# Attention on one core: one pool of seven PSUM banks, maxima spread, output copy on ScalarE, last inputs loaded later

## The edit

Seven banks become one pool, given out by two tables: one for the first unit and one for the next thirteen. Scores, maxima and transposed maxima take the banks that the tables name, in a fixed order on TensorE; each waits for whoever held its bank before. Maxima are reduced in groups of one or two banks (ten groups in the first unit, twelve in the others) instead of eight pairs. The copy of a unit's output goes from VectorE to ScalarE; the reciprocal of a batch's sums is cut into four parts. Sixteen pairs of maxima, one more, lie between the last projections, with the last ones moved one place earlier. The inputs of batches 1 and 2 are loaded without waiting for the ones before, those of batch 3 behind the first stack, and the weights of the output projection and its bias behind them. Eight output tiles instead of seven lie between the last quads.

```diff
-LEAD = 30
-MT_AT = 8
-SLOTS = [e for m in range(ALL) for e in ([("max", m // TILES + 1)] if m % TILES == MT_AT and m < ALL - TILES else [])
-         + [("tile", m)]]
-RING = {slot: n % 3 for n, slot in enumerate(SLOTS)}
+LEAD = 2 * TILES
+WOVEN = UNITS * B - LEAD // TILES
+SCORE_BANK = ((6, 3, 6, 0, 2, 4, 3, 4, 0, 2, 2, 6, 3, 6, 5, 4),
+              (2, 4, 0, 1, 5, 6, 2, 6, 4, 0, 4, 1, 2, 4, 0, 6))
+MAX_BANK = ((1, 5, 6, 1, 2, 6, 5, 3, 0, 1, 4, 5, 1, 2, 0, 3),
+            (1, 5, 6, 2, 3, 4, 0, 1, 5, 3, 2, 6, 5, 3, 1, 5))
+MAX_PLACE = ((0, 1, 8, 2, 9, 10, 3, 4, 11, 12, 5, 13, 6, 14, 15, 7),
+             (8, 0, 9, 1, 2, 10, 3, 11, 12, 13, 4, 14, 5, 15, 6, 7))
+MAX_GROUP = (((0, 1), (1, 2), (3, 2), (5, 2), (7, 1), (8, 2), (10, 2), (12, 2), (14, 1), (15, 1)),
+             ((0, 1), (1, 2), (3, 1), (4, 2), (6, 2), (8, 1), (9, 1), (10, 1), (11, 2), (13, 1), (14, 1), (15, 1)))
+ROWS_BANK = (0, 1)
+ROWS_AT = (6, 9)
+LAST_BANK = (0, 6, 5)
+OUT_BANK = (2, 3, 4, 1)
+UNIT = ("SSSMSMMSSTMSMSSMMMSMMMMSSSMMMMSSS",
+        "SMSSMMSMMMSSSMMMSSMTMSSMSMSMMSSSM")
...
+def of_unit(u):
+    return min(u, 1)
+def score_bank(m):
+    return SCORE_BANK[of_unit(m // TILES)][m % TILES] if m < WOVEN * TILES else LAST_BANK[m % 3]
+def max_place(n):
+    if n >= LEAD:
+        return MAX_PLACE[of_unit((n - LEAD) // TILES)][n % TILES]
+    t, j = n % TILES // G, n % G
+    return TILES // 2 * (1 - j % 2) + T * (j // 2) + t
+def max_bank(n):
+    if n >= LEAD:
+        return MAX_BANK[of_unit((n - LEAD) // TILES)][n % TILES]
+    return 2 + 2 * (n % G // 2) + 1 - n % 2
...
+def turns():
+    order = [("max", n) for n in range(LEAD)]
+    for u in range(WOVEN):
+        m, n = TILES * u, TILES * u + LEAD
+        for kind in UNIT[of_unit(u)]:
+            if kind == "S":
+                order.append(("score", m))
+                m += 1
+            elif kind == "M":
+                order.append(("max", n))
+                n += 1
+            else:
+                order.append(("rows", u + 1))
+    for m in range(WOVEN * TILES, ALL):
+        if m % TILES == ROWS_AT[1] and m < ALL - TILES:
+            order.append(("rows", m // TILES + 1))
+        if m % G == G - 1:
+            order.append(("out", m // G - WOVEN * T))
+        order.append(("score", m))
+    return order + [("out", n) for n in range(OUTS, T * B)]
+def bank_of(slot):
+    kind, n = slot
+    return {"score": score_bank, "max": max_bank, "rows": rows_bank, "out": lambda n: OUT_BANK[n % 4]}[kind](n)
+TURNS = turns()
+EARLIER = {slot: next((e for e in reversed(TURNS[:k]) if bank_of(e) == bank_of(slot)), None)
+           for k, slot in enumerate(TURNS)}
...
-        st_ps = [ps[:, k] for k in (0, 1, 7)]
-        mx_ps = [ps[:, 2 + 2 * k:4 + 2 * k] for k in range(2)]
-        pv_ps = ps[:, 6]
-        fc_ps = [ps[:, 2 + k, 0:DM] for k in range(4)]
-        mt_ps = [own[:, 0:P // 2].bitcast(BF16)[0:MROWS * G * T, :] for own in st_ps]
+        pv_ps = ps[:, 7]
+        fc_ps = [ps[:, k, 0:DM] for k in OUT_BANK]
+        mt_ps = [own[:, 0:P // 2].bitcast(BF16)[0:MROWS * G * T, :] for own in bank]
...
+        def wait_bank(eng, slot):
+            if EARLIER[slot] is None:
                 return
-            kind, k = SLOTS[n - 3]
-            if kind == "tile":
-                eng.wait_ge(s_exp, k + 1)
+            kind, n = EARLIER[slot]
+            if kind == "score":
+                eng.wait_ge(s_exp, n + 1)
+            elif kind == "max":
+                eng.wait_ge(s_red, max_group(n) + 1)
+            elif kind == "rows":
+                eng.wait_ge(s_mtev, n + 1)
             else:
-                eng.wait_ge(s_mtev, k + 1)
+                eng.wait_ge(s_fin, n + 1)
...
-            sp.dma_start(cin[:, 0:T], c_t[0]).then_inc(s_lc, DMA)
-            for n, w in (("k", wk), ("v", wv), ("fc", wfc)):
+            sp.dma_start(cin[:, 0:T], c_t[0]).then_inc(s_lc[0], DMA)
+            for n, w in (("k", wk), ("v", wv)):
                 sp.dma_start(w_sb[n][:, :, :], w.rearrange("(f p) n -> p f n", p=P)).then_inc(s_w, DMA)
-            sp.dma_start(bias[:, :], b_fc.partition_broadcast(P)).then_inc(s_w, DMA)
+            load_inputs(1)
             wait_alone(sp, "sp", s_ones, 1)
             for i in range(2):
                 first = SIDE * i + ROWS
                 sp.dma_start(ks[first:first + MROWS].rearrange("r g c t -> r (g c) t").bitcast(F32),
                              ones[bass.ts(i, MROWS), :].unsqueeze(1).to_broadcast([MROWS, UNITS * PAIRS, S]))\
                   .then_inc(s_full, DMA)
-            for i in range(1, B):
-                wait_alone(sp, "sp", s_lx, DMA * i)
-                wait_alone(sp, "sp", s_lc, DMA * i)
-                load_inputs(i)
+            load_inputs(2)
             write_parts(0)
             load_stacks(0, 0)
+            load_inputs(3)
+            sp.dma_start(w_sb["fc"][:, :, :], wfc.rearrange("(f p) n -> p f n", p=P)).then_inc(s_wfc, DMA)
+            sp.dma_start(bias[:, :], b_fc.partition_broadcast(P)).then_inc(s_wfc, DMA)
             load_stacks(0, 1)
...
+            def unit_output(u):
+                act.wait_ge(s_pv, T * (u + 1))
+                if u >= UNITS * LAST + 2:
+                    act.wait_ge(s_turn, u - UNITS * LAST - 1)
+                elif u >= 2:
+                    act.wait_ge(s_ow[u % 2], DMA * (u // 2))
+                nc.scalar.activation(o_sb[:, u % 2, :], pv_ps, ACT.Identity).then_inc(s_oev, 1)
...
-                nc.scalar.activation(probs[:, q % 4, m % G, :], st_ps[RING["tile", m]], ACT.Exp, scale=SCALE)\
+                nc.scalar.activation(probs[:, q % 4, m % G, :], bank[score_bank(m)], ACT.Exp, scale=SCALE)\
                   .then_inc(s_exp, 1)
+                if m % TILES == 5 and u:
+                    unit_output(u - 1)
...
+            def max_of(u, k):
+                first, size = MAX_GROUP[of_unit(u - LEAD // TILES)][k]
+                own = range(TILES * u + first, TILES * u + first + size)
+                low, high = min(max_bank(n) for n in own), max(max_bank(n) for n in own)
+                src = ps[:, low:high + 1]
+                low, high = min(max_place(n) for n in own), max(max_place(n) for n in own)
+                dst = neg_max[:, u % UNITS].rearrange("p i c t -> p (i c t)")[:, low:high + 1:max(high - low, 1)]
                 if k == 0 and u >= UNITS:
                     dve.wait_ge(s_mp, u - UNITS + 1)
-                dve.wait_ge(s_mx, p + 1)
-                nc.vector.tensor_reduce(neg_max[:, u % UNITS, :, h, t], mx_ps[p % 2], AX.X, ALU.max,
-                                        negate=True).then_inc(s_red, 1)
-
-            def unit_output(u):
-
-                dve.wait_ge(s_pv, T * (u + 1))
-                if 2 <= u < UNITS * LAST + 2:
-                    dve.wait_ge(s_ow[u % 2], DMA * (u // 2))
-                elif u == UNITS * LAST + 2:
-                    dve.wait_ge(s_turn, 1)
-                nc.vector.tensor_copy(o_sb[:, u % 2, :], pv_ps).then_inc(s_oev, 1)
-
-            def recip(b):
+                dve.wait_ge(s_mx, max_group(own[0]) + 1)
+                nc.vector.tensor_reduce(dst, src, AX.X, ALU.max, negate=True).then_inc(s_red, 1)
+            def recip(b, part):
+                own = slice(S // 8 // 4 * part, S // 8 // 4 * (part + 1))
                 dve.wait_ge(s_ds, DMA * UNITS * (b + 1))
-                nc.vector.reciprocal(recips[:, b, :], sums[:, b, :]).then_inc(s_rc, 1)
+                nc.vector.reciprocal(recips[:, b, own], sums[:, b, own]).then_inc(s_rc, 1)
...
-            for p in range(13, ALL // 2):
-                max_pair(p)
-                if p >= 6 * T and p % (2 * T) == 0:
-                    unit_output(p // (2 * T) - 3)
-                if p >= 2 * T * UNITS and p % (2 * T * UNITS) == 6 * T:
-                    recip(p // (2 * T * UNITS) - 1)
+            max_pair(14)
+            max_pair(15)
+            for u in range(LEAD // TILES, UNITS * B):
+                for k in range(len(MAX_GROUP[of_unit(u - LEAD // TILES)])):
+                    max_of(u, k)
+                    if u >= UNITS and u % UNITS == UNITS - 1 and k in (1, 3, 5, 7):
+                        recip(u // UNITS - 1, k // 2)
...
+            def unit(u):
+                def score(k):
+                    score_tile(TILES * u + k)
+                def maximum(k):
+                    max_tile(TILES * u + LEAD + k)
+                score(0)
+                maximum(0)
+                score(1)
+                score(2)
+                maximum(1)
+                maximum(2)
+                values_product(T * u - 1)
+                score(3)
+                maximum(3)
+                maximum(4)
+                maximum(5)
+                score(4)
+                score(5)
+                score(6)
+                maximum(6)
+                maximum(7)
+                maximum(8)
+                score(7)
+                score(8)
+                maximum(9)
+                values_product(T * u)
```

(108 more changed lines are left out.)

48 lines of the change are left out of this document (24 added, 24 removed).

## What the kernel has to compute

```python
qh = _split_heads(layer_norm(q, ln_q_g, ln_q_b) @ w_q.T)      # q = x
kh = _split_heads(layer_norm(k, ln_k_g, ln_k_b) @ w_k.T)      # k = v = ctx_1024
vh = _split_heads(layer_norm(v, ln_v_g, ln_v_b) @ w_v.T)
scores = jnp.einsum('bhqp,bhkp->bhqk', qh, kh) / jnp.sqrt(jnp.float32(P_S))
attn = jax.nn.softmax(scores, axis=-1)
ctx = jnp.einsum('bhqk,bhkp->bhqp', attn, vh)
ctx = ctx.transpose(0, 2, 1, 3).reshape(b, q_l, H_S)
out = ctx @ w_fc.T + b_fc
return q + out
```

## Baseline

| | before |
|---|---|
| time, median of three runs | 263.33 us (261.54 to 263.38) |
| the profiled execution: its time and its span | 261.33 us, 259.3 us |
| busy TensorE / VectorE / ScalarE / GpSimd | 246.4 / 212.6 / 172.8 / 45.6 us |
| granted TensorE clock, mean | 0.993 |

### Profiler output for the unedited kernel

The page is one execution under the profiler, slowest core; times in us unless marked ns, Lnnn a source line. Parts: engine busy times, 40 slices in busy tenths (PEclk is TensorE's granted clock), DMA queues, the critical chain, the costliest instruction groups (busy, mean ns, idle before and its releaser), DMA issues.

```text
span 259.3 us, 4111 instructions
## 1 busy us (share of the span) xinstructions
PE 246.4 (95%) x1319; PEld 110.5 (43%) x1320; DVE 212.6 (82%) x317; ACT 172.8 (67%) x332; POOL 45.6 (18%) x105
## 2 busy tenths in 40 slices
PE   7799969999999999999999999999999999999995
PEld 2347455364443434333333433333343433344464
DVE  5869768897778999999999899999999989943263
ACT  2365635347468787878778787877878787766610
POOL 2000000002020202206013221420615512204000
PEclk9999997999999999999999999999999999999999
DMA  6947999275570543416335264352445600013104
GB/s 198 292 152 221 343 201 338 86 269 133 212 202 4 164 117 116 143 67 163 109 87 169 80 195 124 84 163 83 132 119 156 183 28 5 5 44 124 40 30 172
DMA packets 26218, 36.02 MB, mean 139 GB/s; under 512 B 4390, under 2 KB 12838, under 8 KB 26198
## 3 DMA queue, kind: packets, MB, share of 16 engines
q1 hardware_dynamic: 26198, 35.77, 45.4%
HBM read 21.53 MB, written 13.73 MB: 136 GB/s over the span
## 4 chain that ended last, share of the span: by engine, by line
PE 58%; DVE 21%; DMA 10%; ACT 4%; SPq 3%; issue 2%; DVEq 0%
PE ps L721 18%; PE ps L734 18%; DVE neg_max L538 15%; DMA cin<-context 6%; PE ps L696 6%; PE ps L752 5%; PE ps L668 4%; ACT probs L478 4%; PE ps L677 3%; DVE o_sb L548 3%; DMA k_rows<-parts 3%; PE ps L755 1%; DMA ks<-k_rows 1%; SPq L218 1%; PE ps L658 1%
## 5 line engine op out<-in xcount | busy, mean ns | idle before, releaser
L538 DVE TENSOR_REDUCE neg_max<-ps 128x2 f32<-128x1024 f32 x128 | 150.8, 1219 | 16.4 <-PE ps L696 16.4
L478 ACT ACTIVATE probs<-ps 128x512 f32<-128x512 f32 x256 | 133.3, 602 | 31.9 <-PE ps L721 30.8
L696 PE MATMUL ps<-ks,qs 48*128 48x512 f32 x256 | 98.6, 475 | 2.8 <-DMA ks<-k_rows 2.2
L721 PE MATMUL ps<-qs,ks 51*128 51x512 f32 x256 | 92.1, 447 | 3.1 <-ACT probs L478 0.4
L721 PEld LDWEIGHTS ps<-qs,ks 51*128 51x128 f32 x256 | 41.5, 185 | 67.0 <-ACT probs L478 48.4
L734 PE MATMUL ps<-probs,v_st 128*32 128x512 f32 x512 | 68.0, 604 | 0.0
L696 PEld LDWEIGHTS ps<-ks,qs 48*128 48x128 f32 x256 | 39.7, 185 | 16.9 <-DVE neg_max L538 5.2
L352 POOL TENSOR_TENSOR m_parts<-neg_max,zeros 128x16 bf16<-128x16 f32 x16 | 3.6, 222 | 177.0 <-DVE neg_max L538 168.4
L419 ACT ACTIVATE lnT<-ps,lnc 128x512 f32<-128x512 f32 x24 | 16.9, 776 | 8.1 <-PE ps L658 8.1
L633 DVE TENSOR_TENSOR xin<-ps,xin 128x256 f32<-128x256 f32 x16 | 6.6, 419 | 14.4 <-PE ps L752 12.6
L677 PE MATMUL ps<-w_v,lnT 128*128 128x256 f32 x64 | 16.7, 407 | 0.6 <-DVE parts L528 0.6
(11 more groups left out here) (52 smaller groups left out, 128.5 us busy)
## 6 DMA issues: line engine op xcount, KB each, us to landing
q_rows<-parts SPq DMA_DIRECT2D x8, 512.0 KB, 4.9
k_rows<-parts SPq DMA_DIRECT2D x8, 512.0 KB, 4.3
qs<-q_rows SPq DMA_DIRECT2D x32, 128.0 KB, 2.7
ks<-k_rows SPq DMA_DIRECT2D x32, 128.0 KB, 2.9
unit_out<-o_sb SPq DMA_DIRECT2D x12, 256.0 KB, 2.3
cin<-context SPq DMA_DIRECT2D x4, 512.0 KB, 4.8
qs<-q_rows SPq DMA_DIRECT2D x32, 64.0 KB, 2.5
ks<-k_rows SPq DMA_DIRECT2D x32, 64.0 KB, 2.9
```

The source lines that it names most:

```text
L478: nc.scalar.activation(probs[:, q % 4, m % G, :], st_ps[RING["tile", m]], ACT.Exp, scale=SCALE)\
L538: nc.vector.tensor_reduce(neg_max[:, u % UNITS, :, h, t], mx_ps[p % 2], AX.X, ALU.max, negate=True).then_inc(s_red, 1)
L696: r = nc.tensor.matmul(mx_ps[j // 2][:, i, :], qs[own, g, j // 2, bass.ts(t, P)], ks[own, g, j // 2, :], start=True, stop=True)
L721: nc.tensor.matmul(st_ps[RING["tile", m]], ks[own, g, j // 2, bass.ts(t, P)], qs[own, g, j // 2, :], start=True, stop=True).then_inc(s_st, 1)
```

## Measured

Change in run time: -4.0%.

The kernel after takes 252.17 us (251.19 to 252.71, four runs) beside 262.66 us for the kernel before in the same measurement: ratio 0.960, 95% interval 0.955 to 0.965. The profiled execution took 252.71 us with a span of 250.3 us, against 259.3 us before. Medians are over all executions of a run, and ratios leave out those that took over 1.5% more than the fastest of the same kernel.

The account below looks back on a forecast made before the run. The prediction took VectorE to set the pace in the long middle; 263.3 us less 10.5 us there and 1.3 us before it gave 251.5 us, between 246 and 259, with 0.88 for faster by over 1%.

Parts of the forecast that it names:

- 1.3 us from the head: Before the middle: about 2 us back from reordered loads, less some 0.5 us for the added pair of maxima and late inputs.
- VectorE sets the pace in the middle: Middle: VectorE's reductions and copy, about 9.8 us of a 10.75 us unit, set the pace, with repeated 0.26 us waits.
- A pool of banks removes most of the waits, 0.4 us a unit stay: Middle: six and more banks in a pool remove most of VectorE's 0.26 us waits, leaving 0.4 us a unit.
- Moving the copy lowers VectorE's floor to 9.4 us: Middle: without the copy, four two-bank reductions (4.6 us) and eight one-bank ones (4.8 us) make VectorE's floor 9.4 us.
- ScalarE can take the copy: Middle: ScalarE's sixteen exponentials and the copy of about 0.6 us come near 9.1 us a unit, almost as full as VectorE.
- 14 units x 0.75 us = 10.5 us: Middle: a unit falls from some 10.65 to 9.9 us, 0.75 us over 14 units, 10.5 us in all.
- The wait for the first key stack: Before the middle: TensorE stands 2.22 us; the last inputs no longer going ahead gives about 2 us back.
- the sixteenth pair: Before the middle: the added pair of maxima takes some 0.5 us of the gain from the loads.
- the late inputs of batch 3: Before the middle: the last inputs, loaded later, may take a little more of the gain.
- The last part of the kernel: End of the kernel: the last two units and the output tiles change little.
- The feared other side: Middle: fixed interleaving on TensorE stalls ScalarE and VectorE by turns; units of 10.9 us, kernel 266.5 us; slower by over 1%: 0.05.

## Looking back

### Why the prediction was right in its sum and not in its steps

The time was forecast at 251.5 us and came out at 252.17 us. The sum was 10.5 us from the middle and 1.3 us from the head. Measured were about 4.3 us from the head and about 5 to 6 us from the rest, and the mechanism of the middle was another than was said. Two errors made up for each other, and that the sum came out is luck. The gain has two causes. The new order of the loads alone gave a ratio of 0.984: it ended a wait of 2.22 us of TensorE and the stretch of lower clock that followed it in a part of the executions. The rest, down to 0.960, is the pool with its order of tiles and the moved copy together, which took a unit of the middle from 10.62 to 10.12 us. What they ended was a loop of waits through the three score banks.

**"VectorE sets the pace in the middle": wrong, and the main step.** Before, VectorE was busy for 94% of the middle and was not the pace. With each of its reductions cut from 1219 to 692 ns, the kernel before kept its unit of 10.62 us to the hundredth. The pace was a loop through the three score banks: the first score of a quad, 0.54 us until its exponential starts, 0.65 us until that has freed the bank for the fourth score, 0.43 us for that tile, 1.0 us of values product, next quad: 2.61 us, four times a unit, plus 0.17 us for a transposition. With the exponentials shortened by 0.22 us as well, the quad fell by 0.21 us and the unit to 9.77 us, with TensorE's work unchanged. VectorE's waits of 0.26 us, on which the prediction built, were the trace of that loop.

The Trainium skill, in Perfetto Trace Analysis, section Identifying Performance Opportunities, says to improve the most-contended engine first, for VectorE by its occupancy. Followed alone, that rule would have led astray here: VectorE was the busiest engine but TensorE, whose busy time the profile only models; relieved of 43% of each reduction, it left the kernel at a ratio of 0.998 (0.994 to 1.002). The same section says that a gap that repeats on the engine that should be saturated can mean too few buffers. The trace has such gaps, in each quad 0.26 us on VectorE and 0.55 us on ScalarE with three score banks; more banks in the old order, and nothing else, were not run.

**"A pool of banks removes most of the waits, 0.4 us a unit stay": right in kind, and the size was off.** With the pool and its order the quads' loop is no longer the pace: the values products, 2.6 to 2.8 us apart before, start 2.1, 2.2, 1.9 and 3.9 us apart. VectorE's 9.4 us of work stand in a unit of 10.12 us, so 0.7 us of waits stay, not 0.4. Nor is VectorE's whole work the pace now. The chain of waits in a unit passes through its first three reductions (2.5 us) and then through 7.4 us of TensorE's tiles and products. With the copy put back on VectorE, between the second and the third reduction, the unit goes from 10.12 to 10.52 us, and the kernel to 261.2 us; with halved reductions in the kernel after it falls only to 9.97 us.

**"Moving the copy lowers VectorE's floor to 9.4 us": right.** Where three one-bank reductions follow each other they start 0.60 us apart, as was assumed, and eight of those and four two-bank ones at 1.13 us are 9.4 us, against 9.6 us before. The stretch of twelve reductions takes 9.73 us in the profile mostly because short waits lie in it. Splitting eight maxima out of four pairs costs 0.3 us of work, and the copy that went was 0.6 us.

**"ScalarE can take the copy": right, but only in the new order.** In the old order the copy behind the sixth exponential made the kernel 3.6% slower (unit 11.21 us), since the values product that reuses the output bank came too soon behind it. Behind the fourth exponential it cost 0.08 us a unit and gained nothing. In the new order thirteen tiles stand between the two products instead of eight, and TensorE no longer waits for the copy. So in the old order the move hurts or does nothing. In the new one it is worth 0.4 us in thirteen units, about 5 us: the kernel after with the copy back on VectorE stands at a ratio of 0.996, the whole change at 0.960. Most of the remaining 4 us between those two is the clock: with the copy back, TensorE stands 0.7 us in each unit, and its granted clock fell in all ten executions (means of 0.974 to 0.993), while the kernel after kept 1.00.

**"14 units x 0.75 us = 10.5 us": mis-sized.** A regular unit saves 0.5 us, and two of the twelve that were compared came 0.9 and 0.7 us late, so that the twelve together saved 4.8 us. In the first of the two, which was looked at, the transposed maxima waited in the DMA queue behind the spreading of the reciprocals and the stack loads. Nothing of that was in the prediction. That the order of that queue is the cause is read from the timeline and wasn't tested. The quicker pace by itself is not enough for it: with halved reductions and exponentials in the old order, units of 9.77 us met the same queue and came late by only 0.21 and 0.07 us; there the spreading held the queue for 2.46 us, and for 3.66 us in the kernel after.

**"1.3 us from the head": mis-sized by three.** The new order of the loads alone, in the kernel before, gave 256.8 us, ratio 0.984 (0.979 to 0.988), and the first score 4.4 us earlier. The wait for the first key stack was forecast to give back 2 us and gave 2.22. Beside it TensorE comes 0.6 us earlier to that point. The term that was missing is the clock: in the profiled execution of the kernel before, TensorE came out of the wait at a granted clock of 0.65 to 0.67 over 5 us, so part of it at 1.2 instead of 2.4 GHz. The values projection there took 3.04 instead of 1.99 us, and the stretch to the first score 1.6 us more. The kernel after starts its first score 0.45 us later than the kernel with the new loads alone, which is about what was forecast for the sixteenth pair (0.5), and the late inputs of batch 3 cost nothing that shows. The last part of the kernel, which was to change little, gave 0.9 us, one output tile fewer behind the last product.

The feared other side, units of 10.9 us from stalls by turns, came only where the copy alone was moved, with 11.21 us. Its price was added up a little wrong: 14 units x 0.25 us on 263.3 us are 266.8 us and not 266.5.

What stays open is the share of each table entry, of the one-bank groups and of the new order of TensorE; no run had the one without the other. That these together end the loop is read from the trace of the kernel after.

### What to carry to other kernels

An engine that is busy for 94% with the same small wait again and again need not be the pace. Add up one period step by step, from the release of a buffer to the next. If that sum is the period to the hundredth, the loop is a candidate for the pace; shorten one of its steps and see whether the period follows (here 0.21 of 0.22 us), and cut the busy engine's work and see whether it doesn't (here VectorE's, by 43% of each reduction). A copy that frees a bank must be placed by when the bank is wanted next, and a maximum pair that is reduced together must not straddle a long product: with each values product moved between the two maxima of a pair, the kernel took 303.32 us.

Once the loop is broken, the next limits stand close behind: here 10.12 us a unit by VectorE's first three reductions and TensorE's tiles, 9.97 us by TensorE's tiles almost alone, and a DMA queue that made two units late.

A wait of TensorE can cost more than its length, when the clock falls behind it: here 2.22 us of waiting and 1.6 us of slower work after it.

### What the runs showed of the hardware

A reduction of 1024 columns from PSUM takes 1219 ns and one of 512 columns 683 to 692 ns; an exponential of 512 columns 602 ns and one of 256 columns 385 ns. By these, halving the columns of an instruction leaves 56 to 64% of its time. Back to back, reductions of 512 columns start 0.60 us apart, and those of 1024 columns 1.13 us.

TensorE's granted clock fell in all ten executions of the kernel with the copy back on VectorE: means of 0.974 to 0.993. In its trace (timeline of TensorE, 134 to 146 us; then the windows view, whose columns are the stretch, its length, then busy us and instructions of TensorE, of its weight loads, VectorE, ScalarE and GpSimd, then clock, DMA share, GB/s):

```profile
139.28 0.50 PE L827 MATMUL ps<-qs,ks 51*128 51x512 f32 x1 [0.69 <-DVE neg_max L640]
```

```profile
138.00:140.00 2.00, 1.31 (x9) 0.67 (x7) 2.00 (x4) 1.86 (x4) 2.00 (x2) 1.00 0.76 227
140.00:142.00 2.00, 1.84 (x13) 0.34 (x10) 2.00 (x3) 1.50 (x3) 0.63 (x1) 0.82 0.88 239
142.00:144.00 2.00, 2.00 (x11) 0.95 (x7) 1.29 (x3) 0.84 (x3) 0.00 (x0) 0.50 0.01 4
```

From 142 to 144 us the clock was at half, 1.2 instead of 2.4 GHz. There are three such stretches in this trace, from about 87, 141 and 206 us on, and before each TensorE had stood for 0.63 to 0.70 us for a bank. But it stood for 0.5 to 0.8 us once in nearly every unit, fourteen times from 85 us on, and the clock fell behind three of them. In the head it is alike. Of the five profiled executions in which TensorE waited for the first key stack, four had a lower clock behind the wait (waits of 1.92 to 2.33 us), and one kept 1.00 (1.81 us); the five without that wait kept 1.00 there. So every fall seen in the middle and the head came behind a stand, but not every stand brought one, and the busy share doesn't tell: TensorE had been busy for 9.3 of the 10 us before 140 us, and the kernels with the copy alone on ScalarE and with the values product moved had it busy for 92 and 88% of 100 us and kept a clock of 1.00 there.
